# A fixed order for the first two units of a multi-head attention, on three engines

## What was changed

The first two turns of the loop over units are written out. On TensorE the turn n = 0 is as before; in the turn n = 1 the value projection of unit 4 and the output projection of unit 0 come before the transposes of unit 3, and the query projection of unit 4 comes after them. On VectorE the scaling of the keys of unit 2 goes before a reduction, each value copy goes ahead of the reduction of the queries (unit 3) or of both reductions (unit 4), and the steps of keys and queries are taken apart. On ScalarE the squares, and the inverse norms, of keys and queries are taken apart too: the squares of the keys of unit 3 come before the first probabilities are copied, those of its queries after the first output. The instructions are the same; only their order on each engine differs.

```diff
--- before.py
+++ after.py
@@ -868,10 +868,17 @@
                     pe_T(pe, n)
                     if n == 0:
                         pe_FQ(pe, 3)
+                        pe_FT(pe, 2)
+                    elif n == 1:
+                        pe_FK(pe, 4)
+                        pe_FV(pe, 4)
+                        pe_Y(pe, 0)
+                        pe_FT(pe, 3)
+                        pe_FQ(pe, 4)
                     else:
                         at(pe_F, pe, n + 3)
-                    at(pe_FT, pe, n + 2)
-                    at(pe_Y, pe, n - 1)
+                        at(pe_FT, pe, n + 2)
+                        pe_Y(pe, n - 1)
                     pe_O(pe, n)
                 pe_S(pe, N - 2)
                 pe_T(pe, N - 3)
@@ -924,16 +931,34 @@
                 dve_S(dve, 0)
                 dve_F1(dve, 2, 1)
                 dve_F2(dve, 1, 0)
+                dve_F2(dve, 2, 1)
                 dve_F1(dve, 2, 0)
-                dve_F2(dve, 2, 1)
-                for n in range(N - 3):
-                    dve_T(dve, n)
-                    if n == 0:
-                        dve_F2(dve, 2, 0)
+                dve_T(dve, 0)
+                dve_F2(dve, 2, 0)
+                dve_S(dve, 1)
+                dve_F1(dve, 3, 1)
+                dve_V(dve, 3)
+                dve_T(dve, 1)
+                dve_F2(dve, 3, 1)
+                dve_OL(dve, 0)
+                dve_F1(dve, 3, 0)
+                dve_S(dve, 2)
+                dve_F2(dve, 3, 0)
+                dve_V(dve, 4)
+                dve_F1(dve, 4, 1)
+                dve_T(dve, 2)
+                dve_F2(dve, 4, 1)
+                dve_F1(dve, 4, 0)
+                for n in range(2, N - 3):
+                    if n == 2:
+                        dve_OL(dve, 1)
+                        dve_F2(dve, 4, 0)
+                        dve_S(dve, 3)
                     else:
+                        dve_T(dve, n)
                         at(lambda e, n: (dve_F2(e, n, 1), dve_F2(e, n, 0)), dve, n + 2)
-                    at(dve_OL, dve, n - 1)
-                    at(dve_S, dve, n + 1)
+                        dve_OL(dve, n - 1)
+                        dve_S(dve, n + 1)
                     at(dve_Y, dve, n - 2)
                     at(lambda e, n: (dve_F1(e, n, 1), dve_F1(e, n, 0), dve_V(e, n)), dve, n + 3)
                 dve_T(dve, N - 3)
@@ -1001,8 +1026,24 @@
                 act_V(act, 2)
                 act_FT(act, 1)
                 act_R(act, 2, 0)
+                act_F(act, 3, 1)
                 nc.scalar.copy(c.ident_b[:], c.ident[:]).then_inc(s_ident, 1)
-                for n in range(N):
+                act_T(act, 0)
+                act_S(act, 1)
+                act_R(act, 3, 1)
+                act_FT(act, 2)
+                act_O(act, 0)
+                act_F(act, 3, 0)
+                act_T(act, 1)
+                act_R(act, 3, 0)
+                act_S(act, 2)
+                act_F(act, 4, 1)
+                act_FT(act, 3)
+                act_R(act, 4, 1)
+                act_F(act, 4, 0)
+                act_O(act, 1)
+                act_R(act, 4, 0)
+                for n in range(2, N):
                     act_T(act, n)
                     at(act_S, act, n + 1)
                     at(lambda e, n: (act_F(e, n, 1), act_F(e, n, 0)), act, n + 3)
```

## The program it belongs to

```python
def rmsnorm(x, g, eps=1e-5):
    var = jnp.mean(jnp.square(x), axis=-1, keepdims=True)
    return x * jax.lax.rsqrt(var + eps) * g
...
q = rmsnorm(heads(groupnorm(x) @ Wq), gq)      # 16 heads of 128
k = rmsnorm(heads(ctx @ Wk), gk)
v = heads(ctx @ Wv)
p = softmax(q @ k.T / sqrt(128))
x = x + merge(p @ v) @ Wo
```

## Where the time went without the edit

| | before |
|---|---|
| time, median of 3 runs | 332.39 us (331.77 to 333.6) |
| time of the profiled execution | 332.47 us |
| its span, slowest of 8 cores | 330.7 us (cores 328.1 to 330.7) |
| granted TensorE clock, mean of a core | 0.993 to 0.999 |
| TensorE busy | 302.3 us, 91% of the span |
| VectorE busy | 235.2 us, 71% |
| ScalarE busy | 179.8 us, 54% |
| GpSimd busy | 177.9 us, 54% |

### One profiled run, no edit

The page is one execution under the profiler, slowest core; times in us unless marked ns, Lnnn a source line. Parts: engine busy times, 40 slices in busy tenths (PEclk is TensorE's granted clock), DMA queues, the critical chain, the costliest instruction groups (busy, mean ns, idle before and its releaser), DMA issues. The chain is left out here.

```text
span 330.7 us, 7065 instructions; the slowest of 8 cores (328.1 to 330.7 us)
## 1 busy us (share of the span) xinstructions
PE 302.3 (91%) x2431; PEld 243.3 (74%) x2431; DVE 235.2 (71%) x536; ACT 179.8 (54%) x436; POOL 177.9 (54%) x186
## 2 busy tenths in 40 slices
PE   6897799999999997989999999889989899899993
PEld 2576699988689755757899998456664566499993
DVE  3666667774488797776579773566778767489995
ACT  1567677776256577825676654145432356275640
POOL 1299805082174589912243795879635750106881
PEclk9999799999999999999999999999999999999999
DMA  6959510727000076009534100660000000252000
GB/s 170 275 195 274 111 51 0 287 42 254 0 3 0 1 198 247 3 1 250 213 145 143 51 0 3 200 232 2 2 1 2 2 0 2 69 220 97 0 2 32
DMA packets 12380, 31.25 MB, mean 95 GB/s; under 512 B 4149, under 2 KB 7993, under 8 KB 10426
## 3 DMA queue, kind: packets, MB, share of 16 engines
q1 hardware_dynamic: 12058, 29.37, 27.8%
q0 software_dynamic: 288, 1.44, 1.5%
HBM read 30.54 MB, written 0.26 MB: 93 GB/s over the span
## 5 line engine op out<-in xcount | busy, mean ns | idle before, releaser
L121 ACT CAST moe_wh<-moe_raw 128x768 fp32r<-128x768 f32 x45 | 37.2, 833 | 0.0
L129 DVE TENSOR_TENSOR moe_wl<-moe_raw,moe_wh 128x768 fp32r<-128x768 f32 x35 | 34.6, 990 | 3.6 <-ACT moe_wh L121 3.6
L1539 ACT ACTIVATE L_pT<-L_psE 128x1024 f32<-128x1024 f32 x20 | 20.5, 1024 | 25.5 <-PE L_psE L1503 25.5
L3163 POOL TENSOR_TENSOR L1moe_hl<-L1moe_hf,L1moe_hh 128x256 fp32r<-128x256 f32 x22 | 20.0, 921 | 25.1 <-ACT L1moe_hh L3203 22.4
L1518 DVE TENSOR_REDUCE L_mxp<-L_psS 128x8 f32<-128x1024 f32 (+2 forms) x24 | 24.7, 1042 | 7.7 <-PE L_psS L1489 7.4
L544 POOL TENSOR_TENSOR moe_wl<-moe_raw,moe_wh 128x1024 fp32r<-128x1024 f32 x9 | 21.4, 2376 | 9.3 <-ACT moe_wh L534 8.7
L129 POOL TENSOR_TENSOR moe_wl<-moe_raw,moe_wh 128x768 fp32r<-128x768 f32 x12 | 22.7, 1889 | 2.5 <-DVE L3moe_hl L2448 2.2
L534 POOL CAST moe_wh<-moe_raw 128x1024 fp32r<-128x1024 f32 x9 | 11.2, 1253 | 22.1 <-PE l_psY L701 22.1
L711 DVE TENSOR_REDUCE l_ss<-l_sq 128x4 f32<-128x512 f32 x16 | 10.4, 680 | 13.1 <-ACT l_sq L753 13.1
L3002 PE MATMUL L1moe_psGU<-L1in_xh,moe_wh 128*128 128x256 f32 x88 | 18.2, 288 | 0.8 <-issue 0.7
L3002 PE MATMUL L1moe_psGU<-L1in_xh,moe_wl 128*128 128x256 f32 x88 | 17.6, 281 | 0.0
(11 more groups left out here) (502 smaller groups left out, 1050.0 us busy)
## 6 DMA issues: line engine op xcount, KB each, us to landing
moe_raw<-in_L_pack SPq DMA_DIRECT2D x14, 1152.0 KB, 8.4
moe_raw<-in_L_attn SPq DMA_DIRECT2D x12, 512.0 KB, 6.4
moe_raw<-in_L_pack SPq DMA_DIRECT2D x2, 768.0 KB, 5.2
L1moe_spread<-in_c_gate_spread POOLq DMA_DIRECT2D x1, 1152.0 KB, 11.4
moe_raw<-in_L_pack SPq DMA_DIRECT2D x1, 384.0 KB, 3.1
x<-in_x SPq DMA_DIRECT2D x1, 256.0 KB, 3.1
w_L1q<-in_L_xattn_Wq SPq DMA_DIRECT2D x1, 256.0 KB
w_L1d<-in_L_xattn_Wkv_dca SPq DMA_DIRECT2D x1, 256.0 KB
```

Source lines behind the costliest of these rows:

```text
L121: copy(self.c.wh[:, s], self.c.raw[:, s]).then_inc(self.s_hi, 1)
L129: ops.tensor_tensor(self.c.wl[:, s], self.c.raw[:, s], self.c.wh[:, s].bitcast(F32), ALU.subtract).then_inc(self.s_lo, 1)
L1539: nc.scalar.activation(pT[m % 2][:], psE[:], ACT.Exp, scale=SCALE).then_inc(s_ex, 1)
L3163: nc.gpsimd.tensor_tensor(hl[u % SETS][:], hf[u % HF][:], hh[u % SETS][:].bitcast(F32), ALU.subtract).then_inc(s_hl, 1)
```

## Measured

Faster: a run takes 0.74% less time than it did.

| | before | after |
|---|---|---|
| time, median | 332.29 us (332.39 us in the runs ahead of the prediction) | 330.31 us |
| ratio of the times, 95% interval | | 0.9926 (0.9911 to 0.9941) |
| profiled execution: time, span of the slowest core | 332.47 us, 330.7 us | 330.51 us, 328.7 us |
| spans of the cores | 328.1 to 330.7 us | 326.0 to 326.5 us on six, 328.7 us on cores 0 and 4 |
| TensorE busy, slowest core | 302.3 us | 300.8 us |

By the ratio the kernel is faster by 0.74%, which is 2.5 us (2.0 to 3.0 us by the interval); the two medians are 2.0 us apart. The ratio leaves out the few executions in which a whole die ran at a lower granted clock (two of 20 before, one of 20 after).

What follows compares the result with a forecast made beforehand. TensorE was taken to bound the stage; 0.7 + 2.3 - 0.6 + 1.7 gave 4.1 us on core 0, 2.4 us on a core like core 6, taken as 3.2 us. Predicted 329.2 us, range 327.7 to 331.2 us.

Steps and rivals of the forecast that it cites:

- The lost clock: Core 0 after its pause: 3.80 us at granted clock 0.55, 1.7 us of lost full-speed work, should mostly come back; core 6 nothing.
- the earlier scaling of the keys: Key projection of unit 3: its 1.66 us wait for unit 2's key scaling shrinks, TensorE gains about 0.7 us.
- TensorE's order: From the second unit on: only moves a query projection behind products whose inputs are ready; no term in the sum.
- The value copy's wait goes, less 0.6 us for the keys: Output product of unit 0: 2.30 us wait disappears, copy done near 32.6 us; scores of unit 2 then cost 0.6 us.
- The feared pause in the steady loop: Steady loop: late query factors and maxima make units wait for exponentials, clock falls again, about 334.5 us; chance of slower 0.05.
- never idle from 40 us on: TensorE from 40 us to the kernel's end: it is the limit, so nearly all the gain should reach the end.
- the sums of two cores, 4.1 and 2.4 us: All terms summed: 4.1 us gained on core 0, 2.4 us on one like core 6; 3.2 us taken, as the slowest decides.

## Looking back

### Why the prediction was right in the time, and which of its steps were not

The forecast was 329.2 us and a gain of 3.2 us; measured were 330.31 us and a ratio of 0.9926 (0.9911 to 0.9941), a gain of 2.5 us. The direction and the range were right. That the size came so near is partly luck. The lost clock was priced too high, the earlier scaling of the keys was counted in full, though no gain from it could be measured, and a new wait in the next unit was left out. Against these three stands TensorE's order, which was counted at nothing and is worth over a microsecond of the stage.

**The main cause.** Before, TensorE stood still 2.30 us ahead of the output product of unit 0, since the value copy that frees its bank stood on VectorE behind two reductions, which waited for ScalarE's squares; close behind it stood waits that it hid, for scaled keys, normalised probabilities and scaled queries (0.95 to 1.35 us, up to 0.79 us and 1.12 to 1.39 us once the ones ahead were gone), and after the pause the clock fell on six of eight cores. The change takes this chain away but for some 0.4 us for the keys and, on two cores, 0.6 us for the probabilities. From the scores of unit 0 to those of unit 4 a core took 30.44 us before and 27.53 after (means of eight cores). No single order did that. With the value copy of unit 3 moved alone the kernel's ratio was 0.9996 (0.9973 to 1.0018): TensorE waited for the scaled keys (0.95 to 1.35 us) and the probabilities (up to 0.79 us) in its place, and the slowest cores gained nothing. With the new order of unit 3 on all engines and unit 4 as before, it was 0.9939 (0.9916 to 0.9962) and the stretch 28.35 us: 2.09 of the 2.91 us. The rest needs unit 4's part on all engines.

**The value copy's wait goes, less 0.6 us for the keys: right.** The forecast was 2.3 - 0.6 = 1.7 us. The copy now ends at 34.09 us, 9.8 us after the start of the scores of unit 0 (the forecast of 32.6 us is the same on its core), and the transposes at 34.89, so nothing waits for it; the scores of unit 2 wait 0.37 us for the keys. From the scores of unit 1 to those of unit 2 a core at full clock took 7.03 us before, and after it took 5.06 to 5.32 us on six of eight cores: 1.7 to 2.0 us.

**0.7 us from the earlier scaling of the keys: right as a step, nearly nothing as a gain.** From the scores of unit 0 to those of unit 1 it took 7.37 us before and 6.64 after. But with that one swap undone the stretch to the scores of unit 4 took 27.69 us instead of 27.53, and the ratio was 0.9914 (0.988 to 0.9948), not told apart from 0.9926. On four of eight cores of the changed kernel GpSimd's subtraction held one of VectorE's first two normalisations, which took 2.35 to 2.51 us instead of some 0.7. With the swap undone no transposes waited for such a normalisation; in the changed kernel it starts 0.56 us later against TensorE's work, and TensorE waits for it or for the scaling behind it. These four cores took 27.77 to 28.34 us, the other four 26.76 to 27.02. The forecast did not ask what else the moved work would meet.

**1.7 us of clock to come back on a core where it fell: too large.** The mechanism is right. With the pause filled by eight dummy matmuls, the waits left as they were, the granted clock stayed at 1.00 on all eight cores, where it had fallen on six. But the stretch shrank by 0.34 us, and the ratio was 0.9981 (0.9961 to 1.0002). The step that failed is taking the lost work of one core (3.80 us at 0.55, 1.7 us) for lost time. What the clock is worth depends on VectorE's second normalisation. Where that took 0.69 to 1.20 us, a core whose clock fell needed 15.97 us from the scores of unit 1 to those of unit 3 and one at full clock 14.6: 1.4 us. Where it took 1.87 to 2.06 us, they needed 16.0 and 15.5 us: 0.5 us, since at full speed TensorE came to the wait for it sooner. Over 49 executions of the kernel before, a core whose mean clock was 0.990 to 0.9945 had a span of 330.15 us and one with a higher clock 329.22 us, a difference of 0.9 us and not 1.7.

**TensorE's new order only moves a projection whose inputs are ready: wrong.** The forecast gave it zero. With TensorE's order in the second turn put back, and all else as changed, the ratio was 0.9956 (0.9932 to 0.998) instead of 0.9926, and the stretch 1.15 us longer. The query projection of unit 4 writes the bank of unit 3's queries, which VectorE had not yet scaled; in the old place it waited 1.12 us. The profile of before has no row for this wait, as the scores ahead of it came later (on core 0 the queries were scaled by 38.51 us, and the projection started at 40.76); it would have followed from what the steps wait for, once the earlier scores were put on the time line. The order works only together with the other engines': with their steps of unit 4 put back, and so without its early value copy, the wait for a value copy came back one unit later, 2.05 us long on all eight cores, and the ratio was 0.9991 (0.9971 to 1.0011).

**The feared pause in the steady loop: there, but small.** The forecast's counter-case said that late queries and maxima would make the loop wait and the kernel take 334.5 us. From the scores of unit 3 to those of unit 4 it does take 7.71 us on six cores and 8.60 on two, where it had been 7.32: 0.6 us on the mean. It is one unit and not each, and the clock doesn't fall. With VectorE's and ScalarE's steps of unit 4 put back together with TensorE's, the step was 7.32 us again, and with TensorE's put back alone it was 7.71, so the 0.39 us are the price of the two other engines' order. The two cores with 8.60 us have a wait on top of it. On core 3 of the changed kernel a normalisation of 2.13 us stood on VectorE ahead of the scaled queries, and TensorE waited 0.86 us for them (the other core has 2.12 and 0.85 us):

```profile
38.14 2.13 DVE L740 TENSOR_TENSOR l_pn<-l_pr,l_rl 128x512 f32<-128x512 f32 x1
...
42.81 0.50 PE L621 MATMUL l_psQK<-moe_wh,l_xh 128*128 128x512 f32 x1 [0.86 <-DVE l_qk L725]
```

**From the core to the kernel.** The stage gained 2.9 us, the kernel 2.5. The forecast called TensorE never idle from 40 us on, which holds on core 0 up to 64 us (from 80 to 88 us it was busy for 7.40 of 8.00 us), yet most of the gain did reach the end. In the changed kernel's executions the slowest core had a mean clock of at most 0.9945 in 11 of 19; such cores (0.990 to 0.9945) had a mean span of 328.66 us, against 326.37 of those above. In the profiled execution the clock of such cores fell ahead of the stage: cores 0 and 4 had 0.79 at 8 to 16 us and spans of 328.7 us, and the others 1.00 there and at most 326.5 us. The forecast took 3.2 us for the slowest core from the sums of two cores, 4.1 and 2.4 us; that is near the gain of a typical core in this stage, and not that of the slowest of eight. What sets off the early fall on one core and not on another was not tried.

### What to carry to other kernels

When the profile names one wait, ask what the same engine would wait for next if it were gone, and go through the semaphores of the following steps with the new times: here waits of 0.95 to 1.35 us and of up to 0.79 us came in place of the 2.30 us, and the move that removed only the named one gained the kernel nothing. Count a lost clock only as far as the engine would have had work whose inputs were ready: here that was 1.4 us of 1.7 on some cores and 0.5 us on others. When the slowest core sets the time, read every core: what helps the typical one can leave the slowest as it was. A projection that reuses a bank belongs behind work that needs nothing of the step that frees the bank, and here that paid only with the other engines' programs cut to the same order.

### What the runs showed of the hardware

VectorE's normalisation has both operands in SBUF and took 0.69 us alone. While GpSimd's subtraction (2.39 us, its operands in SBUF too) ran, it made almost no headway: it ended 0.54 us after the subtraction did on core 1 of the changed kernel (28.30 and 28.84 us), and 0.55 us after it on core 0 of the kernel before:

```profile
27.06 2.37 POOL L544 TENSOR_TENSOR moe_wl<-moe_raw,moe_wh 128x1024 fp32r<-128x1024 f32 x1
...
28.56 1.42 DVE L740 TENSOR_TENSOR l_pn<-l_pr,l_rl 128x512 f32<-128x512 f32 x1
```

The scaling of the queries (L725), with one operand in PSUM, took its 0.68 us on core 3 in the middle of a subtraction, and a subtraction that started second took 2.70 us instead of 2.39. The Trainium skill (SBUF — State Buffer, section "SBUF: two separate sides") states that such a pair of instructions contends for a shared pair of ports, as an exclusive lock: whichever starts first has it for the whole instruction, and the other blocks. The traces here agree in the main: the normalisation that came second took 2.49 us and ended after the subtraction; the one that came first took 0.84 us, which is still 0.15 us more than alone.

So cores that run one program at one clock spread in this stage by what the normalisation meets. With the pause filled, all clocks at 1.00, the first two normalisations took 1.38 and 1.16 us on core 0 and the stretch 29.19 us; on core 1 they took 2.28 and 2.04 us, and the stretch 30.33 us. All eight cores fall into these two kinds: three with a first normalisation of 1.38 to 1.40 us and a stretch of 29.19 to 29.23 us, five with 2.27 or 2.28 us and 30.33 to 31.15 us.
